# A layer's picked rows to q, k and v: bias products placed anew, a function table loaded ahead, tokens put into the scatter's PSUM banks

### What does this kernel compute?

```python
c = sigmoid(x) * (num / max(den, 1e-8)) * (0.8 + 0.2 * tf)   # num, den: scans over k, both ways
# layer 0: 32 tokens of each sequence are picked by the score c @ w_router
score = c @ w_router                      # top 32 of 256 tokens, in 4 sequences
xs = c[picked]                            # 128 rows of 256 channels
h  = rms_norm(xs, ln1)                    # xs * rsqrt(mean(xs^2) + 1e-6) * ln1
q, k, v = rope(h @ wq + bq), rope(h @ wk + bk), h @ wv + bv
x1 = xs + attention(q, k, v) @ wo         # 16 heads of 128, 8 of keys
y  = x1 + (silu(rms_norm(x1, ln2) @ w_gate) * (rms_norm(x1, ln2) @ w_up)) @ w_down
out = c, with sigmoid(score) * (y - xs) added at the picked rows
x = x + out
# layer 1: c from the new x in the same way, then the router's logits c @ gate_w, top 6 of 64 experts
```

### What does the change do?

Among the PE instructions before the q, k and v products three groups of idle products go or are replaced by bias products, and the order of the latter is changed. The transposes of the place matrix stand in the middle of the selection, whose banks change. ScalarE takes a square root of a constant ahead of the one that is used, and evicts the rotation table's rows in DVE's stead. In the place of idle products after the output projection, x + c is put into banks 0 to 3 (`keep_tokens`) and the scatter products are added to it; the addition of c to x moves ahead on DVE. The gated block uses banks 4 to 7. ScalarE takes layer 1's sigmoid from the banks (`gate1`) and copies the banks to xT (`rows1_kept`); `gated` multiplies by quarters. The gate of the picked rows is applied with one operation at the end instead of two. Core of the diff:

```diff
             sp.wait_ge(S("scatter0_done"), 4)
-            sp.wait_ge(S("x1_ready"), 4)
...
+            def gate1():
+                for i in range(4):
+                    ct, ch = divmod(i, 2)
+                    act.wait_ge(S("scatter0_done"), i + 1)
+                    s.activation(cT[:, ct, ch * CHUNK:(ch + 1) * CHUNK], bank[i][:], ACT.Sigmoid).then_inc(S("sig_ready"), 1)
+
+            def rows1_kept():
+                for i in range(4):
+                    ct, ch = divmod(i, 2)
+                    s.copy(xT[:, ct, ch * CHUNK:(ch + 1) * CHUNK], bank[i][:]).then_inc(S("x1_ready"), 1)
...
-                s.copy(onehotT[:, 4 * j:4 * j + 4, :], bank[6 + j][:].rearrange("p (a c) -> p a c", a=4)).then_inc(S("ohT_ready"), 1)
+                s.copy(onehotT[:, 4 * j:4 * j + 4, :], bank[(6, 0)[j]][:].rearrange("p (a c) -> p a c", a=4)).then_inc(S("ohT_ready"), 1)
+            s.activation(col0[:, 10:11], col0[:, 9:10], ACT.Sqrt)
             act.wait_ge(S("ohT_done"), 3)
             s.copy(placeT, bank[5][:, T:2 * T].rearrange("p (a c) -> p a c", a=2)).then_inc(S("ohT_ready"), 1)
             act.wait_ge(S("ssq0"), 1)
             s.activation(col0[:, 4:5], col0[:, 1:2], ACT.Sqrt, bias=col0[:, 9:10]).then_inc(S("rms0"), 1)
+            act.wait_ge(S("sel_done"), 2)
+            s.copy(cs, bank[5][:, 64:64 + TABW]).then_inc(S("gate0_ready"), 1)
             act.wait_ge(S("score0_ready"), 1)
...
-                s.activation(su0[:, 4 * j:4 * j + 4, :], bank[j][:].rearrange("p (a c) -> p a c", a=4), ACT.Silu).then_inc(S("silu0"), 1)
-
-            gate(1)
+                s.activation(su0[:, 4 * j:4 * j + 4, :], bank[(4, 6)[j]][:].rearrange("p (a c) -> p a c", a=4), ACT.Silu).then_inc(S("silu0"), 1)
+
+            gate1()
+            rows1_kept()
...
-            def cond(l):
+            def gated(l):
                 dve.wait_ge(S("ratio_ready"), l)
-                for ct in range(CT):
-                    dve.wait_ge(S("sig_ready"), 2 * l + ct + 1)
-                    v.tensor_tensor(cT[:, ct, :], cT[:, ct, :], ratio[l % 2][:, ct, :], ALU.mult).then_inc(S("c_ready"), 1)
+                for i in range(4):
+                    ct, ch = divmod(i, 2)
+                    cc = slice(ch * CHUNK, (ch + 1) * CHUNK)
+                    dve.wait_ge(S("sig_ready"), CT + 4 * (l - 1) + i + 1)
+                    v.tensor_tensor(cT[:, ct, cc], cT[:, ct, cc], ratio[l % 2][:, ct, cc], ALU.mult).then_inc(S("c_ready"), 1)
...
-            v.tensor_copy(xs, bank[0][:, 0:C]).then_inc(S("xs_ready"), 1)
+            v.tensor_copy(xs, bank[6][:, 0:C]).then_inc(S("xs_ready"), 1)
...
-            dve.wait_ge(S("sel_done"), 2)
-            v.tensor_copy(cs, bank[5][:, 64:64 + TABW]).then_inc(S("xs_ready"), 1)
             dve.wait_ge(S("xnT_done"), 1)
             for ct in range(CT):
-                v.tensor_scalar(hT0[:, ct, :], bank[6][:, ct * P:(ct + 1) * P], vecs[:, V_LN1 + ct:V_LN1 + ct + 1], None,
+                v.tensor_scalar(hT0[:, ct, :], bank[5][:, T + ct * P:T + (ct + 1) * P], vecs[:, V_LN1 + ct:V_LN1 + ct + 1], None,
...
             num(1, 0)
+            for ct in range(CT):
+                v.tensor_tensor(xT[:, ct, :], xT[:, ct, :], cT[:, ct, :], ALU.add).then_inc(S("c0_ready"), 1)
             num(1, 1)
             dve.wait_ge(S("wo_done"), 1)
             step(v.tensor_tensor(x1, bank[4][:, 0:C], xs, ALU.add))
             sumsq(x1, 6)
-            v.tensor_copy(ao, bank[4][:, 0:C])
+            dve.wait_ge(S("gate0_ready"), 2)
+            v.tensor_scalar(ao, bank[4][:, 0:C], col0[:, 8:9], None, ALU.mult)
...
-                                bank[2 + j][:].rearrange("p (a c) -> p a c", a=4), ALU.mult).then_inc(S("hm0_ready"), 1)
-                if j == 0:
-                    for ct in range(CT):
-                        v.tensor_tensor(xT[:, ct, :], xT[:, ct, :], cT[:, ct, :], ALU.add)
+                                bank[(5, 7)[j]][:].rearrange("p (a c) -> p a c", a=4), ALU.mult).then_inc(S("hm0_ready"), 1)
             quotient(1)
-            dve.wait_ge(S("gate0_ready"), 1)
             dve.wait_ge(S("down0_done"), 1)
-            step(v.tensor_tensor(dl, bank[5][:, 0:C], ao, ALU.add))
-            v.tensor_scalar(dl, dl, col0[:, 8:9], None, ALU.mult).then_inc(S("dl_ready"), 1)
-
-            for i in range(4):
-                ct, ch = divmod(i, 2)
-                dve.wait_ge(S("scatter0_done"), i + 1)
-                xx = xT[:, ct, ch * CHUNK:(ch + 1) * CHUNK]
-                v.tensor_tensor(xx, xx, bank[i][:], ALU.add).then_inc(S("x1_ready"), 1)
-
-            cond(1)
+            v.scalar_tensor_tensor(dl, bank[4][:, 0:C], col0[:, 8:9], ao, ALU.mult, ALU.add).then_inc(S("dl_ready"), 1)
+
+            gated(1)
...
-            idle(7, 1)
+            qkv_bias(7)
             for i in range(NT):
                 pe.wait_ge(S("onehot_ready"), i // 2 + 1)
-                last = tr(bank[6 + i // 4][:, (i % 4) * P:(i % 4 + 1) * P], onehot[:, i * P:(i + 1) * P], ident)
+                last = tr(bank[(6, 0)[i // 4]][:, (i % 4) * P:(i % 4 + 1) * P], onehot[:, i * P:(i + 1) * P], ident)
                 if i % 4 == 3:
                     last.then_inc(S("ohT_done"), 1)
             pe.wait_ge(S("ctok0_ready"), 4)
             for i in range(NT):
                 pe.wait_ge(S("ohT_ready"), i // 4 + 1)
-                last = mm(bank[0][:, 0:C], onehotT[:, i, :], ctok0[:, i, :], start=(i == 0), stop=(i == NT - 1))
+                if i == NT // 2:
+                    pe.wait_ge(S("onehot_ready"), B + 1)
+                    for h in range(2):
+                        last = tr(bank[5][:, T + h * P:T + (h + 1) * P], place[:, h * P:(h + 1) * P], ident)
+                    last.then_inc(S("ohT_done"), 1)
+                last = mm(bank[6][:, 0:C], onehotT[:, i, :], ctok0[:, i, :], start=(i == 0), stop=(i == NT - 1))
             last.then_inc(S("sel_done"), 1)
-            pe.wait_ge(S("onehot_ready"), B + 1)
-            for h in range(2):
-                last = tr(bank[5][:, T + h * P:T + (h + 1) * P], place[:, h * P:(h + 1) * P], ident)
-            last.then_inc(S("ohT_done"), 1)
 
             def rows_to_channels(n):
                 pe.wait_ge(S("xn_ready"), n + 1)
+                to = (bank[5][:, T:T + C], bank[6][:, 0:C])[n]
                 for ct in range(CT):
-                    last = tr(bank[6][:, ct * P:(ct + 1) * P], xn[:, ct * P:(ct + 1) * P], ident)
+                    last = tr(to[:, ct * P:(ct + 1) * P], xn[:, ct * P:(ct + 1) * P], ident)
                 last.then_inc(S("xnT_done"), 1)
 
-            qkv_bias(7)
             pe.wait_ge(S("ohT_ready"), 3)
             for h in range(2):
                 last = mm(bank[5][:, 64:64 + TABW], placeT[:, h, :], table[:, h, :], start=(h == 0), stop=(h == 1))
             last.then_inc(S("sel_done"), 1)
+            qkv_bias(0)
+            pe.wait_ge(S("gate0_ready"), 1)
+            rows_to_channels(0)
             pe.wait_ge(S("xs_ready"), 1)
-            qkv_bias(0)
-            idle(6, 2)
-            rows_to_channels(0)
-            pe.wait_ge(S("xs_ready"), 2)
-            idle(5, 1)
-            qkv_bias(5)
+            qkv_bias(6)
             pe.wait_ge(S("hT0_ready"), 2)
             for j in range(8):
                 w, cc = (wq, j) if j < 4 else (wk, j - 4) if j < 6 else (wv, j - 6)
-                if j == 6:
-                    qkv_bias(6)
+                if j == 5:
+                    qkv_bias(5)
                 for ct in range(CT):
                     last = mm(bank[j][:], hT0[:, ct, :], w[:, ct, cc * CHUNK:(cc + 1) * CHUNK], start=False, stop=(ct == CT - 1),
                               skip_group_check=True)
@@ -1477,38 +1478,45 @@
                 pe.wait_ge(S("oT0_ready"), h // 4 + 1)
                 last = mm(bank[4][:, 0:C], oT0[:, h, :], wo[:, h, :], start=(h == 0), stop=(h == NH - 1))
             last.then_inc(S("wo_done"), 1)
-            idle(7, 5)
+
+            def keep_tokens(i):
+                ct, ch = divmod(i, 2)
+                pe.wait_ge(S("c0_ready"), B + ct + 1)
+                mm(bank[i][:], ident, xT[:, ct, ch * CHUNK:(ch + 1) * CHUNK], start=True, stop=False)
+
+            keep_tokens(0)
+            keep_tokens(1)
             rows_to_channels(1)
-            idle(7, 1)
+            keep_tokens(2)
             pe.wait_ge(S("hT0_ready"), 4)
             pe.wait_ge(S("mlp0_in"), 48)
             for j in range(2):
-                for w, base, name in ((wg0, 0, "gate0_done"), (wu0, 2, "up0_done")):
+                for w, bk, name in ((wg0, (4, 6)[j], "gate0_done"), (wu0, (5, 7)[j], "up0_done")):
                     for i in range(4):
                         f = 4 * j + i
                         for ct in range(CT):
-                            last = mm(bank[base + j][:, i * P:(i + 1) * P], w[:, ct, f * P:(f + 1) * P], h2T0[:, ct, :],
+                            last = mm(bank[bk][:, i * P:(i + 1) * P], w[:, ct, f * P:(f + 1) * P], h2T0[:, ct, :],
```

(32 more changed lines are left out.)

### Where does the old version spend its time?

One profiled execution on the slowest core, in us unless ns is written; L12 is line 12 of the kernel. 1 busy time (PEld: TensorE's weight loads), 2 busy tenths in 40 slices (PEclk: granted clock), 3 DMA queues, 4 the chain that ended last, 5 costly groups with the idle time before them and its releaser, 6 DMA issues.

```text
span 454.7 us, 5110 instructions
## 1 busy us (share of the span) xinstructions
PE 400.9 (88%) x1680; PEld 216.3 (48%) x1680; DVE 360.4 (79%) x663; ACT 215.9 (47%) x398; POOL 108.5 (24%) x76
## 2 busy tenths in 40 slices
PE   0988999989988597998999999999999999998673
PEld 0433454677834255675677773444444344433220
DVE  4999969885989679897997879617986966449995
ACT  2864655563236645656774683521111141157780
POOL 1000004200000233343220000047684844540000
PEclk9999899989999599999999999999999999999897
DMA  7930000550039328775677530350000000000011
GB/s 278 396 155 1 2 0 0 210 196 0 1 129 322 104 64 222 209 237 159 214 232 241 215 116 1 138 233 0 1 0 0 0 0 1 1 0 0 1 48 46
DMA packets 12251, 47.45 MB, mean 104 GB/s; under 512 B 2897, under 2 KB 5434, under 8 KB 9794
## 3 DMA queue, kind: packets, MB, share of 16 engines
q1 hardware_dynamic: 11074, 43.20, 27.0%
q0 software_dynamic: 1152, 3.93, 3.8%
HBM read 44.76 MB, written 2.37 MB: 104 GB/s over the span
## 4 chain that ended last, share of the span: by engine, by line
PE 45%; DVE 29%; issue 14%; POOL 5%; DMA 4%; ACT 2%; POOLq 0%; DVEq 0%; SPq 0%
PE bank L1710 7%; PE bank L1697 6%; POOL arena L391 5%; PE bank L1574 4%; PE bank L1742 3%; PE bank L1739 3%; PE bank L1446 3%; DMA arena<-token_rows,arena 2%; PE bank L1355 2%; PE bank L1665 2%; PE bank L1490 2%; PE bank L1478 2%; PE bank L1629 1%; DMA vecs<-in_vecs 1%; DVE ekT L1319 1%
## 5 line engine op out<-in xcount | busy, mean ns | idle before, releaser
L676 ACT ACTIVATE early<-bank 128x512 f32<-128x512 f32 (+1 forms) x24 | 14.3, 597 | 86.0 <-PE bank L1710 76.6
L1574 PE MATMUL bank<-onehot,rows 128*128 128x512 f32 x192 | 52.4, 413 | 0.0
L1244 DVE TENSOR_TENSOR early<-early,bank 128x512 f32<-128x512 f32 (+1 forms) x24 | 16.4, 685 | 37.8 <-ACT early L676 34.3
L391 POOL DMA_INDIRECT arena<-token_rows,arena x24 | 30.6, 1275 | 54.4 <-PE bank L1612 48.5
L1710 PE MATMUL bank<-arena 128*128 128x512 f32 (+1 forms) x96 | 42.2, 600 | 0.1
L1574 PEld LDWEIGHTS bank<-onehot,rows 128*128 128x128 f32 x192 | 34.7, 193 | 10.3 <-issue 3.5
L1697 PE MATMUL bank<-cT,arena 128*128 128x512 f32 x80 | 37.9, 596 | 0.0
L402 POOL TENSOR_TENSOR early<-early,arena 128x512 f32<-128x512 f32 (+1 forms) x12 | 20.1, 1672 | 62.4 <-DMA arena<-pair_weights 55.6
L408 POOL TENSOR_TENSOR early<-early,arena 128x512 f32<-128x512 f32 x10 | 22.3, 2232 | 29.6 <-DVE early L1244 29.6
L1063 DVE TENSOR_SCALAR onehot<-const,arena 128x1024 fp32r<-128x1024 f32 x24 | 18.0, 754 | 10.7 <-PE bank L1574 10.3
L1710 PEld LDWEIGHTS bank<-arena 128*128 128x128 f32 (+1 forms) x96 | 15.7, 181 | 22.6 <-issue 21.2
(11 more groups left out here) (367 smaller groups left out, 858.9 us busy)
## 6 DMA issues: line engine op xcount, KB each, us to landing
arena<-in_w_gateup SPq DMA_DIRECT2D x16, 768.0 KB
arena<-in_w_down SPq DMA_DIRECT2D x8, 768.0 KB
arena<-in_wq SPq DMA_DIRECT2D x1, 2048.0 KB
arena<-in_wo SPq DMA_DIRECT2D x1, 2048.0 KB, 7.7
const<-in_const SPq DMA_DIRECT2D x1, 1688.0 KB, 10.7
arena<-in_w_upgate SPq DMA_DIRECT2D x1, 1408.0 KB, 5.8
kT<-in_kT SPq DMA_DIRECT2D x2, 512.0 KB, 4.9
xT<-in_xT SPq DMA_DIRECT2D x1, 1024.0 KB, 7.9
```

Source lines behind the costliest of these rows:

```text
L391: g.indirect_dma_start(xg[:, t % XRING, :], None, scratch[:, :], bass.IndirectOffsetOnAxis(ap=toki[:, t:t + 1].bitcast(U32), axis=0)).then ...
L1574: return mm(bank[2 * ct + ch][:], rows1[:, i % RRING, part, ct * P:(ct + 1) * P], onehot1[:, t, ch * CHUNK:(ch + 1) * CHUNK], start=False, ...
```

### How fast was the old version?

| what | before |
|---|---|
| median of 3 runs | 456.92 us (455.61 to 457.77) |
| profiled execution, its time | 456.5 us |
| profiled execution, its span | 454.7 us |
| PE busy | 400.9 us (88%) |
| DVE busy | 360.4 us (79%) |
| ACT busy | 215.9 us (47%) |
| share of the chain that ended last: PE, DVE, issue | 45%, 29%, 14% |
| PE granted clock, mean | 0.968 |

### Did it help?

The edit saved 1.2% of the run time.

The changed kernel took 450.64 us (median of 4 runs, 447.65 to 452.98) against 456.41 us (4 runs, 455.61 to 457.77): a ratio of 0.9878, 95% interval 0.984 to 0.9917, so 5.8 us less. In a later call it took 453.62 us (7 runs) against 457.44 us (13 runs): 0.9915, 0.9884 to 0.9945, so 3.8 us less. The profiled execution took 450.25 us, its span 448.4 us (454.7 before).

The account below looks back on a forecast made before the run. TensorE's order of work was taken to set the pace, DVE and ScalarE handing it operands. Savings of 3.7 + 2.3 + 1.3 = 7.3 us, less a little, made 6.7 us: 450.2 us, range 447.6 to 452.8.

Parts of the forecast that it names:

- First stretch: From the picked rows to the first q product: idle products go, one bias product moves ahead; q starts 3.7 us earlier.
- The table loaded ahead: Before q, k and v: the square root waits 1.28 us for its table; loaded early, rows come near 63.35 us.
- Second stretch: After the output projection: two token products (1.9 us) replace ten idle passes (4.29 us), transposes wait for rows; 2.3 us less.
- Third stretch: Before layer 1's sigmoid: four additions go, sigmoids follow the scatter directly, four ScalarE bank copies give some back; 1.3 us less.
- "A little less": Taken off the 7.3 us sum for a token product before the scatter and the later expert loop, leaving 6.7 us.
- The way to the other side: Without idle products the clock falls; at half clock the 14.2 us of q, k, v products double: 464 us; slower 0.02.

### Why the prediction came out near

The forecast was 450.2 us (447.6 to 452.8), 6.7 us below the 456.9 us before. Measured were 450.64 us, 5.8 us below the kernel before, and in a later call 453.62 us, 3.8 us below it; so the gain was smaller than forecast both times, and the later time lies above the range. The main cause of the gain is the shorter chain behind attention: with the part up to q, k and v put back as before, the kernel still took 453.55 us against 456.77 us (0.7% less, interval 0.3% to 1.1%), and with that part alone 456.08 us, which is no measurable gain. What that part adds to the whole change (5.8 or 3.8 us less 3.2, so 0.6 to 2.6 us) isn't clear of the noise. The two stretches behind attention were not run apart; their shares are read from the chains. The changed kernel was profiled twice, at 450.25 and 452.83 us (first and second profile below).

- **First stretch, idle products gone and one bias product moved ahead of the selection (3.7 us forecast).** From the end of the selection to the first q product it is 3.8 us shorter, as forecast. The step that failed is the start it was counted from: the selection itself was taken as unchanged and ended 1.8 us later, since TensorE's granted clock was at half for longer (0.63 of full in 48 to 62 us against 0.88) and two transposes (0.22 us) stand in it. The first q product came 2.0 us earlier and not 3.7. Whether the new order makes the low stretch longer is open: it lasted 3.4 and 6.8 us in the two profiles with the old order and bias products of 8 rows, and 6.8 to 10.2 us in the four with the new one.
- **The table loaded ahead.** The prediction had the square root wait 1.28 us for its table, and made the early load a condition of the first stretch. It is not: with the square root of a constant taken out the first q product follows the rows' copy after the same 3.41 us. The load of 1.28 us had become hidden because ScalarE copies the place matrix before the selection ends and is free earlier. The prediction priced the load where it stood before the change and did not move it with the rest of ScalarE's order.
- **Second stretch, token products in the place of idle ones (2.3 us forecast).** This is 1.4 us in the first profile: DVE's addition of 2.35 us was said to fit into a slack of 3.08 us, but DVE came earlier by 2.0 us only, while the products of probabilities and values ran at full clock and ended the projection 3.7 us earlier, so DVE was 0.9 us late (residual sum at 107.14 us, projection done at 106.28). In the second profile, where these products were slow, the projection and the sum met (109.13 and 109.15 us) and the stretch was 2.2 us shorter, near the forecast. The slack depended on the clock: in the first profile 1.6 us came from it ahead of the projection's end, and 0.7 of them (an estimate: 3.93 us from the projection's end to the first gate product, less 3.20 in the second profile) went into the wait for DVE.
- **Third stretch, sigmoid straight from the banks (1.3 us forecast).** 2.0 us: the scores were used 7.40 us after the first scatter product instead of 9.40. The additions gone are 0.7 us of it. Behind the last scatter product there were an addition (0.69 us), a sigmoid of 1.06 us and a multiplication of 1.2 us; now there are a sigmoid of 0.60 and a multiplication of 0.69 us, as both go by quarters of cT instead of halves. The forecast named the shorter sigmoids but not the shorter multiplication, and it took something off for ScalarE's four bank copies, without a price of its own. They cost nothing on the chain: they run beside the multiplication and DVE's scans, and the scans (2.36 us) end last.
- **"A little less" for the expert loop.** This was 0.6 us for a token product and everything behind; 0.9 us came, but as a loss of 2.1 and a gain of 1.2. From the use of layer 1's scores to the first expert product the changed kernel takes 2.1 us longer (29.94 against 27.83). TensorE stands at half clock there for longer (0.66 against 0.74 in 140 to 160 us) and six idle passes take 4.44 us instead of 2.74; they then lie on the chain. The same way takes 29.5 to 29.9 us in four of the five profiles that have the tokens in the banks, all four at 0.66. It takes 27.9 us in the fifth and 27.6 to 27.8 us in the three without the tokens, all four at 0.74. The fifth, the run without the square root of a constant, then took 292.8 us from there to the end of the span, where the others took 289.3 to 291.1, so it kept nothing of it. Why the low clock lasts longer is open; it wasn't tried.
- **The way to the other side.** The prediction named half clock through all q, k and v products, 14 us more. Of the kind, only pieces came: 1.6 us with the selection, and 20 passes of q, k and v that took 10.6 us instead of 8.9 in one profile of the changed kernel.

So 7.2 us of the 7.3 us summed for layer 0 are in the first profile, but not item by item: the selection cost 1.8 us that the sum didn't have (1.6 of them by the clock), another clock stretch gave 0.9 us that it didn't have either, and the third stretch 0.7 us more than its term. The nearness of the total is partly luck.

The bias products have 8 rows of input. Taken over 128 rows at equal passes, with zeros below, the kernel before had no half clock in 48 to 62 us and took 452.64 us against 457.44 us; the changed one took 449.11 us, and 453.62 us with 8 rows. So this edit gives 4.5 to 4.8 us to either kernel, more than the change itself, and the change is worth about 3.5 us (452.64 less 449.11) with it and 3.8 us without. It does more than lift the clock before q, k and v: bias products also follow each other closer (0.86 us on the chain instead of 1.05), and 2.2 of the 4.1 us between the profiled spans of the kernel before lie behind the first q product. How much of its gain is the clock's is not shown. With 128 rows, too, the first q product of the changed kernel comes only 2.0 us earlier (64.92 us against 66.87), and the loss behind the routing remains (29.8 us against 27.6).

The Trainium skill, "ScalarE: Activation LUTs", section "What ACT_TABLE_LOAD costs", puts a load at about 1283 ns, which the trace shows (1.28 us), and a drain of about 1380 ns to every switch: here a load that was waited for started 0.02 us after ScalarE's copy before it (61.52 + 0.37 us, then 61.91 us), and the activation behind it 0.01 us after its end (61.91 + 1.28 us, then 63.20 us), so no such drain shows here, and the measurement decides.

### To carry to other kernels

Price a piece that is moved ahead by where its neighbours will stand too: a table load or an eviction may be hidden by a different part of the same edit. Before counting on idle products removed, look at what granted clock the rows around them show, in more than one profile: here the low stretch ahead of q, k and v lasted 3.4 to 10.2 us. Where products of few rows can be made full at equal passes, try it: here it gave more than the reordering. When a gain is followed along the chain, follow it past the changed code: here 2.1 of 7.2 us were lost within 30 us behind it, and the 290 us after that gave 1.2 back.

### What did the runs show of the hardware?

- Bias products of 8 rows and of 128 rows last the same, 587 and 592 ns a pass of 512 columns (medians), but on the chain a product of two passes takes 1.05 us with 8 rows and 0.86 us with 128. In the kernel before four such products lie on the chain around q, k and v. The Trainium skill, "TensorE: Matmul & The Clock Gate", section "Why this matters for your kernels", says that a single product of 32 rows takes the time of one with 128; with 8 rows this trace agrees for the duration, and for the spacing of passes it doesn't.
- With 8-row products running just before, the granted clock fell to 1.2 GHz between 50.6 and 53.6 us in all six profiles, though PE was busy for most of the time (in the changed kernel's first profile for 14.00 of the 14 us from 48 to 62 us). With 128-row ones, one profile of each kernel, it did not fall there in one, and in the other only near 55 us. PE had waited 0.93 us in both, near 52.3 us, and 0.75 us in the kernel before with 8 rows, so the wait alone doesn't decide.
- Runs of one kernel in one call differ by up to 1.5% (452.91 to 459.49 us, the kernel before). In the changed kernel's first four the mean granted clock goes with the time: 0.969 in the fastest (447.65 us), 0.954 in the slowest (452.98 us). In its runs with 128 rows it doesn't: 0.969 at 446.56 us, 0.976 at 448.59 us.
